# A convolution chain on one core: the number of fetched taps follows the stage, samples are turned half a tile later, ScalarE folds distances

## The chip, the core and the metric

The kernel runs on one core of a Trainium2 chip. The metric is the time of one execution in microseconds (us) on the device. The core has TensorE (PE, matrix products; PEld is its weight load), VectorE (DVE), ScalarE (ACT), GpSimd (POOL) and SyncE (SP, which here only starts transfers). They run side by side and wait for each other through semaphores.

## The reference, cut to what matters

Four layers follow each other on 32 images of 32 channels and 32 x 32 pixels, each on a normalised input and with a residual sum. The change touches the fourth, a deformable 3 x 3 convolution: each pixel computes nine sampling places, reads the picture there bilinearly, and the 9 x 32 samples go through one matrix.

```python
x = x + _L0_conv_ref(_gn(x), ...)   # patches, one of eight expert convolutions each
x = x + _L1_conv_ref(_gn(x), ...)   # convolution with mixed weights
x = x + _L2_conv_ref(_gn(x), ...)   # nearest of 512 codes
x = x + _L3_conv_ref(_gn(x), ...)   # the deformable convolution:
    off = einsum('nchw,oc->nohw', inputs, w_grid) + b_grid
    px, py = (base + koff + off + 1) * 0.5 * (W - 1)
    sampled = tap(x0, y0, wx0*wy0) + tap(x1, y0, wx1*wy0) + tap(x0, y1, wx0*wy1) + tap(x1, y1, wx1*wy1)
    out = conv(sampled, w_conv, stride 3)
```

## The kernel before, in words

The images go in eight groups of four. A group passes through a **front**: the first three layers and the sampling places of the fourth. The sampling itself is done in tiles of 128 pixels of one image, 32 tiles a group, 256 in all (N counts them), and each tile in two **halves** (J = 2N + d, d = 0 or 1). While the front of group g runs, the 32 tiles of group g - 1 are strewn between its steps by a table (`PLACE`) that gives each stage of the front a number of halves: row0, row1, row2, row3 and y five each (the expert convolution, five rows of patches), features 1, pool 4, mix 2, conv1 1, norm2 2 (the middle), scores 20 (the nearest code), spell 1, pick 1, norm3 2, rows 2, near 3 (the sampling places). So halves 50 to 74 of a group's 64 lie in row0 to y, 11 to 20 in the middle, 21 to 40 in scores, 41 to 49 in spell to near. Every engine has its instructions written out in this order and keeps to it; only semaphores join them. The last 78 halves have no front beside them (the **tail**).

Of the nine taps of a tile, six are **strung** and three **fetched**.

- A strung tap: SP spreads the tile's row places to all partitions (`zs`), ACT makes a tent function of them (`make_tent`, two Abs and one Relu), PE multiplies the tent by the picture (`strips`, L1316, three taps a half, in one of three PSUM banks), DVE multiplies by the column distances `near` (L960, into one of four `strip` buffers), and the five columns are then added up into `samp`, by DVE (L974) in rows and tail, by POOL (`add_columns`, L640, L642, L646) in scores to near, and half by half in the middle.
- A fetched tap: POOL starts an indirect transfer for it (`fetch`, L603) three tiles ahead, into one of three buffers, as soon as DVE has weighed the tile that used the buffer (L968, half d = 0).

PE then turns the samples (`turn_samples`, L1300, L1303), at the end of half 2N + 1 those of tile N - 1; it waits there for the sums, also POOL's. ACT copies them out, and every four tiles PE multiplies them by the weights (`convolve`).

POOL's order in a half with d = 1 is: first fetch for tile N + 3, column sums of the half before, the other fetches; with d = 0 only column sums. In near, POOL subtracts (L627), DVE folds (L1260) and POOL clips (L634) the column distances of the group to come.

Of the kernel before, what the change touches and what calls it, by code (L numbers as in the profile page):

```python
# [39 lines left out]
HELD = 4  # L40
DENSE = 3
STRUNG = HALVES * DENSE
FETCHED = TAPS - STRUNG
# [39 lines left out]
def build(nc, A):  # L83
    ctx = ExitStack()
    with ctx:
# [26 lines left out]
        wc = sb("wc", [PARTK, 3, C])  # L112
# [47 lines left out]
        block = sb("block", [128, IMG * TILES, STRUNG])  # L160
        rowsum_sb = sb("rowsum", [128, G0, NV])
# [3 lines left out]
        floors = sb("floors", [128, 2, IMG * TILES, FETCHED])  # L165
        rests = sb("rests", [128, 2, IMG * TILES, FETCHED])
        away = sb("away", [128, 2, IMG * TILES, FETCHED])
        share = sb("share", [128, 2, IMG * TILES * FETCHED, 2, 2])
        place = sb("place", [128, IMG * TILES * FETCHED])
        corner = sb("corner", [128, 2, IMG * TILES * FETCHED], U32)  # L170
        fetched = sb("fetched", [128, FETCHES, FETCHED, CORNERS, C])
        weighted = sb("weighted", [128, 2, CORNERS, FETCHED, C])
# [8 lines left out]
        samp = sb("samp", [128, 2, HALVES * PARTK])  # L181
        samp_t = sb("samp_t", [PARTK, SET, 3, 128])
# [77 lines left out]
        folded = sem("folded")  # L260
# [48 lines left out]

        def added_by_pool(J):  # L310
            if J >= LEFT:
                return False
            reached = (J + SHIFT) % (HALVES * GROUP_TILES) - SHIFT
            name = [name for name, (lo, hi) in PLACE.items() if lo <= reached < hi][0]
            return J % HALVES in ON_POOL.get(name, ())
# [22 lines left out]
        def _(sp):  # L338
# [18 lines left out]
            def spread_rows(N):  # L357
# [8 lines left out]
                sp.dma_start(zs[:, N % SPREADS, :],  # L366
                             bass.AP(src.tensor, src.offset + STRUNG * 128 * n, [[0, 128], [1, STRUNG * 128]])
# [64 lines left out]
            def load_slice(k, v):  # L432
# [8 lines left out]
                elif k > 0:  # L441
                    sp.wait_ge(rows_out, 16 * k)
                s = v % SLICES
# [99 lines left out]
        def _(pool):  # L543
# [10 lines left out]
            for r in range(3):  # L554
                pool.dma_start(wc[:, r, :], A["w_conv"][PARTK * r:PARTK * (r + 1), :]).then_inc(loaded_later, 16)
# [32 lines left out]
            def fetch(N, k):  # L588
                if N >= ALL:
                    return  # L590
                b, n = divmod(N, GROUP_TILES)
                t, i = divmod(n, IMG)
                if n == 0 and k == 0:
# [6 lines left out]
                if N >= FETCHES and k == 0:  # L600
                    pool.wait_ge(weighed, N - FETCHES + 1)
# [18 lines left out]
            def subtract(g):  # L620
# [5 lines left out]
                v = pos[:, 0].rearrange("p i (t k) -> p (i t) k", k=TAPS)[:, :, 0:STRUNG].unsqueeze(3)  # L626
# [4 lines left out]
            def clip(g):  # L631
                e = near[:, g % 2].rearrange("p i t d x -> p (i t d) x")
                pool.wait_ge(folded, g + 1)
                pool.tensor_scalar(e, e, 1.0, 0.0, ALU.add, ALU.max).then_inc(near_ready, 1)  # L634

            def add_columns(J):
                N, d = divmod(J, HALVES)
                y = strip[:, J % HELD]
# [4 lines left out]
                if N >= 2:  # L643
                    pool.wait_ge(samp_turned, N - 1)
                pool.wait_ge(summing, 2 * by_pool(J))
                pool.tensor_tensor(samp[:, N % 2, PARTK * d:PARTK * (d + 1)], y[:, :, 0], y[:, :, 1], ALU.add  # L646
                                   ).then_inc(summed, 1)
# [16 lines left out]
            for g in range(GROUPS):  # L664
# [23 lines left out]
                at("near", 0, 2)  # L688
                clip(g)
                at("near", 2)  # L690
# [9 lines left out]
        def _(act):  # L700
# [16 lines left out]
            def copy_samples(N):  # L717
                act.wait_ge(samp_turned, N + 1)
                act.copy(samp_t[:, N % SET], PT[0:PARTK, 0:384].rearrange("p (r n) -> p r n", r=3)).then_inc(samp_sb, 1)  # L719

            def make_tent(N, piece):
                if N >= ALL:
                    return
                if piece == 0:
                    act.wait_ge(spread_in[N % SPREADS], 16 * (N // SPREADS + 1))
                    if N >= TENTS:
                        act.wait_ge(strip_done, HALVES * (N - TENTS + 1))
                if piece < KC:
                    w = tent[:, N % TENTS].rearrange("p c d n -> p c (d n)")
# [828 lines left out]
```

## Time and profile before

| | us |
|---|---|
| median of three runs | 2029.81 |
| lowest and highest | 2021.01, 2040.14 |
| the profiled execution, its own time | 2035.5 |
| span from its first to its last instruction | 2033.7 |

Busy of the span: PE 1651.1 us (81%), DVE 1469.9 (72%), ACT 1198.8 (59%), POOL 1193.8 (59%). The mean granted TensorE clock is 0.928 of full speed. These shares are means over stages with different limits, so the stages have to be read one by one. A row of a timeline gives the start, how long it lasted, the engine, the line, the operation and, in brackets, how long the engine had been idle and what ended that.

### The profile page before, as it was taken

How to read it: one execution, taken by the hardware profiler on the slowest of the kernel's cores; microseconds unless marked ns; L12 is line 12 of the kernel's file. 1: busy time of each engine (PE TensorE's matmuls, PEld its weight loads, DVE VectorE, ACT ScalarE, POOL GpSimd, SP SyncE). 2: the span in 40 equal slices, each digit the busy share in tenths (PEclk: the TensorE clock that was granted, in tenths of full speed). 3: DMA queues.
4: the chain of work that ended last, by engine and by line, in shares of the span. 5: the costliest groups of instructions: out<-in, count | busy, mean ns of one | idle time of the engine just before them, and what ended most of it. 6: DMA issues, size and time to landing. Idle time of an engine off the chain costs nothing.

```text
span 2033.7 us, 48767 instructions
## 1 busy us (share of the span) xinstructions
PE 1651.1 (81%) x18498; PEld 1353.8 (67%) x18498; DVE 1469.9 (72%) x3155; ACT 1198.8 (59%) x1803; POOL 1193.8 (59%) x1578
## 2 busy tenths in 40 slices
PE   0238538988989798888989798888989798997998
PEld 0113336768856687667866697667866687677998
DVE  3137727887779777886779777886779857886776
ACT  0003135766657566766667575766657566665986
POOL 3000126677657756677657766677557765667664
PEclk9995569999989999999989998999989999998999
DMA  7754296568855696559855696559855696224553
GB/s 186 155 127 132 65 198 183 148 171 196 220 143 178 168 203 191 143 160 215 222 148 174 166 219 188 142 166 209 200 166 163 163 221 165 71 75 132 147 144 88
DMA packets 286460, 333.16 MB, mean 164 GB/s; under 512 B 215336, under 2 KB 225576, under 8 KB 282004
## 3 DMA queue, kind: packets, MB, share of 16 engines
q1 hardware_dynamic: 250756, 236.26, 45.0%
q0 software_dynamic: 28048, 80.41, 16.1%
q10 hardware_dynamic: 7424, 13.37, 1.9%
q8 instruction: 149, 2.44, 0.5%
q14 instruction: 83, 0.68, 0.1%
HBM read 256.45 MB, written 60.09 MB: 156 GB/s over the span
## 4 chain that ended last, share of the span: by engine, by line
PE 53%; DVE 13%; POOL 9%; issue 7%; DMA 7%; SPq 5%; DVEq 4%; ACT 2%; ACTq 0%; POOLq 0%
PE bank L1316 28%; PE bank L1415 7%; PE bank L1303 4%; POOL fetched L603 4%; PE bank L1373 4%; PE bank L1400 3%; PE bank L1300 2%; DVE code L1174 2%; DVEq L1173 2%; SPq L429 2%; SPq L447 2%; PE bank L1285 2%; DVE onehot L1181 2%; POOL strip L640 2%; POOL strip L642 1%
## 5 line engine op out<-in xcount | busy, mean ns | idle before, releaser
L603 POOL DMA_INDIRECT fetched<-row_pairs,corner x768 | 743.5, 968 | 529.7 <-DVE weighted L968 343.8
L1316 PE MATMUL bank<-picture,tent 128*128 128x160 f32 x6144 | 955.8, 310 | 4.8 <-issue 4.8
L1316 PEld LDWEIGHTS bank<-picture,tent 128*128 128x128 f32 x6144 | 877.5, 196 | 105.5 <-issue 66.2
L960 DVE TENSOR_TENSOR strip<-bank,near 128x480 f32<-128x480 f32 x512 | 333.1, 651 | 194.0 <-PE bank L1316 189.9
L730 ACT ACTIVATE tent<-zs,row_at_sb 128x768 f32<-128x768 f32 x512 | 450.8, 928 | 33.8 <-PE bank L1316 17.9
L734 ACT ACTIVATE tent<-tent 128x1536 f32<-128x1536 f32 x256 | 380.2, 1485 | 46.3 <-issue 23.4
L1415 PE MATMUL bank<-cb,xs 64*128 64x512 f32 x512 | 225.8, 700 | 26.2 <-DVE code L1174 17.6
L719 ACT COPY samp_t<-bank 96x384 f32<-96x384 f32 x256 | 119.9, 469 | 162.3 <-PE bank L1303 160.8
L1300 PE MATMUL bank<-ident_sb,samp 128*96 128x128 f32 x512 | 103.1, 285 | 124.7 <-ACT fin L715 46.7
L974 DVE TENSOR_REDUCE samp<-strip 128x96 f32<-128x480 f32 x274 | 179.0, 653 | 25.7 <-PE bank L1303 0.5
L1172 DVE MAX8 top<-bank 128x8 f32<-128x512 f32 x256 | 175.5, 686 | 28.5 <-PE bank L1415 27.8
L1174 DVE FIND_INDEX8 code<-top,bank 128x8 uint32<-128x512 f32 x256 | 176.8, 690 | 0.3 <-issue 0.3
L798 ACT COPY xs<-xn 32x128 f32<-32x128 f32 x256 | 75.6, 295 | 149.4 <-PE bank L1415 131.6
L1303 PE MATMUL bank<-ident_sb,weighted 128*96 128x128 f32 x1024 | 162.7, 284 | 0.0
L708 ACT ACTIVATE sd<-ve 128x1 f32<-128x1 f32 x32 | 6.5, 202 | 259.4 <-DVE ve L895 259.4
L1300 PEld LDWEIGHTS bank<-ident_sb,samp 128*96 128x96 f32 x512 | 61.4, 130 | 138.5 <-issue 98.7
L968 DVE TENSOR_TENSOR weighted<-fetched,share 128x384 f32<-128x384 f32 x256 | 148.1, 579 | 0.0
L1415 PEld LDWEIGHTS bank<-cb,xs 64*128 64x128 f32 x512 | 70.4, 205 | 102.0 <-issue 96.3
L640 POOL TENSOR_TENSOR strip<-strip 128x192 f32<-128x192 f32 x238 | 132.6, 557 | 5.7 <-DVE strip L960 0.9
L642 POOL TENSOR_TENSOR strip<-strip 128x96 f32<-128x96 f32 x238 | 120.1, 505 | 18.7
L1303 PEld LDWEIGHTS bank<-ident_sb,weighted 128*96 128x96 f32 x1024 | 123.2, 132 | 0.8
L646 POOL TENSOR_TENSOR samp<-strip 128x96 f32<-128x96 f32 x238 | 102.2, 429 | 35.0 <-POOL strip L642 1.3
(145 smaller groups left out, 1448.9 us busy)
## 6 DMA issues: line engine op xcount, KB each, us to landing
zs<-z_rows SPq DMA_DIRECT2D x256, 384.0 KB
picked_weights<-arena SPq DMA_DIRECT2D x15, 1800.0 KB
arena<-picked_weights SPq DMA_DIRECT2D x24, 720.0 KB
arena<-windows SPq DMA_DIRECT2D x288, 50.0 KB
arena<-xp SPq DMA_DIRECT2D x96, 136.0 KB
fetched<-row_pairs,corner POOLq DMA_INDIRECT x768
slice<-picked_weights SPq DMA_DIRECT2D x16, 720.0 KB
arena<-row_pairs SPq DMA_DIRECT2D x64, 160.0 KB, 4.9
```

What stands on the lines that cost most here:

```text
L603: pool.indirect_dma_start(fetched[:, N % FETCHES, k].rearrange("p q c -> p (q c)"), None, pairs_dram[b % 2], bass.IndirectOffsetOnAxis(ap= ...
L640: pool.tensor_tensor(y[:, :, 0:2], y[:, :, 0:2], y[:, :, 2:4], ALU.add).then_inc(summing, 1)
L730: act.activation(w[:, piece], zs[:, N % SPREADS, :], ACT.Abs, bias=row_at[:, piece:piece + 1])
L734: act.activation(w, w, ACT.Relu, bias=1.0, scale=-1.0).then_inc(tent_ready, 1)
L960: dve.tensor_tensor(y, STRIPS[J % 3][:, 0:DENSE * XW * C].rearrange("p (d c x) -> p d c x", d=DENSE, c=C), w.broadcast_to([128, DENSE, C, ...
L974: dve.tensor_reduce(samp[:, N % 2, PARTK * d:PARTK * (d + 1)], strip[:, J % HELD], AX.X, ALU.add).then_inc(samp_ready, 1)
L1172: dve.max(top[:, i, :], SCORES[n % 2][:, :])
L1174: dve.max_index(code[:, i, :], top[:, i, :], SCORES[n % 2][:, :]).then_inc(score_read, 1)
L1300: pe.transpose(PT[0:PARTK, 128 * r:128 * (r + 1)], samp[:, N % 2, PARTK * r:PARTK * (r + 1)], ident[:])
L1303: m = pe.matmul(PT[0:PARTK, 256:384], weighted[:, N % 2, q].rearrange("p k c -> p (k c)"), ident[:], start=(q == 0), stop=(q == CORNERS - ...
L1316: m = pe.matmul(STRIPS[j % 3][:, XW * C * e:XW * C * (e + 1)], tent[:, N % TENTS, c, DENSE * d + e], picture[:, b % 2, i, c], start=(c == ...
L1415: pe.matmul(SCORES[n % 2][:, :], xs2[half, i // 2, :], cb2[half, :], start=True, stop=True).then_inc(score_done, 1)
```

## The change

A tile's stage now decides. In row0 to y and scores to near, five taps are strung (three in the half d = 0, two in d = 1) and four fetched; in the middle and the tail it stays at six and three. The tent, the spread, the strips, the products, the sums and the weighing take the tile's own number of taps. POOL's order in a half with d = 1 becomes two fetches, column sums, the other fetches. Samples get three buffers in place of two, and PE turns tile N - 2 after the first half of tile N, which is one half later; the copies and `convolve` move by one half too. In near, ACT does Abs and Relu in place of DVE's fold and POOL's clip. Some scratch of the corners moves into a shared region (SP waits for it), the corners of four taps are computed, `corner_ready` is signalled after the shares, and one more 128-row copy of the weights is loaded at the start.

```diff
-FETCHED = TAPS - STRUNG
+FETCHED = 4
+TURNED = 3
+        FEWER = ('features', 'pool', 'mix', 'conv1', 'norm2', 'tail')
+        def first_fetched(N):
+            return 1 if stage_of(HALVES * N) in FEWER else 0
+        def strung(N):
+            return TAPS - FETCHED + first_fetched(N)
+        def in_half(J):
+            N, d = divmod(J, HALVES)
+            return DENSE if d == 0 else strung(N) - DENSE
...
             def fetch(N, k):
-                if N >= ALL:
+                if N >= ALL or k < first_fetched(N):
                     return
...
-            def clip(g):
-                e = near[:, g % 2].rearrange("p i t d x -> p (i t d) x")
-                pool.wait_ge(folded, g + 1)
-                pool.tensor_scalar(e, e, 1.0, 0.0, ALU.add, ALU.max).then_inc(near_ready, 1)
...
                 if d == 1:
                     fetch(N + FETCHES, 0)
+                    fetch(N + FETCHES, 1)
                 if J > 0 and added_by_pool(J - 1):
                     add_columns(J - 1)
                 if d == 1:
-                    fetch(N + FETCHES, 1)
                     fetch(N + FETCHES, 2)
+                    fetch(N + FETCHES, 3)
...
+                act.wait_ge(away_ready, g + 1)
+                e = near[:, g % 2].rearrange("p i t d x -> p (i t d x)")
+                act.activation(e, e, ACT.Abs)
+                act.drain()
+                act.activation(e, e, ACT.Relu, bias=1.0, scale=-1.0).then_inc(near_ready, 1)
...
-                for e in range(DENSE):
+                for e in range(in_half(j)):
...
-                if d == 0 and N % SET == 1 and N > SET:
+                if d == 1 and N % SET == 1 and N > SET:
                     convolve(N // SET - 1)
-                if d == HALVES - 1 and N > 0:
-                    turn_samples(N - 1)
+                if d == 0 and N > 1:
+                    turn_samples(N - 2)
```

Two places show the order. The first is POOL in near, from the subtraction on: before, and then in the change (`fetched` is a fetch, `strip` and `samp` the column sums, `near` the distances).

```order
L627 TENSOR_TENSOR near<-pos,column_at_sb 128x960
L603 DMA fetched<-row_pairs,corner 128x128
L640 TENSOR_TENSOR strip<-strip 128x96x2
L642 TENSOR_TENSOR strip<-strip 128x96
L646 TENSOR_TENSOR samp<-strip 128x96
L603 DMA fetched<-row_pairs,corner 128x128 x2
L640 TENSOR_TENSOR strip<-strip 128x96x2
L642 TENSOR_TENSOR strip<-strip 128x96
L646 TENSOR_TENSOR samp<-strip 128x96
L634 TENSOR_SCALAR near<-near 128x960
```

```order
L647 TENSOR_TENSOR near<-columns,column_at_sb 128x960
L623 DMA fetched<-row_pairs,corner 128x128 x2
L656 TENSOR_TENSOR strip<-strip 128x96x2
L658 TENSOR_TENSOR strip<-strip 128x96
L662 TENSOR_TENSOR samp<-strip 128x96
L623 DMA fetched<-row_pairs,corner 128x128 x2
L656 TENSOR_TENSOR strip<-strip 128x64x2
L658 TENSOR_TENSOR strip<-strip 128x64
L662 TENSOR_TENSOR samp<-strip 128x64
L623 DMA fetched<-row_pairs,corner 128x128 x2
```

Two fetches stand ahead of the first sums in place of one, four in a tile in place of three; the sums of the second half are of 64 in place of 96, and the clip is gone.

The second is PE from the last halves of near into row0 (`tent` rows are strips, two of them a tap; `samp` and `weighted` rows turn the samples; `slice` is the expert convolution).

```order
L1316 MATMUL bank<-picture,tent 128x160 x12
L1300 MATMUL bank<-ident_sb,samp 96x128 x2
L1303 MATMUL bank<-ident_sb,weighted 96x128 x4
L1373 MATMUL bank<-slice 32x64 x60
L1316 MATMUL bank<-picture,tent 128x160 x6
```

```order
L1343 MATMUL bank<-picture,tent 128x160 x4
L1400 MATMUL bank<-slice 32x64 x60
L1343 MATMUL bank<-picture,tent 128x160 x6
L1325 MATMUL bank<-ident_sb,samp 96x128
L1325 MATMUL bank<-ident_sb,samp 64x128
L1329 MATMUL bank<-ident_sb,weighted 128x128 x4
```

The turn that stood ahead of the expert convolution now stands behind it and one more half of strips.

## Rows read from the trace of the kernel before

**Rows 1.** The page: busy time of each engine, and the chain by engine.

```profile
PE 1651.1 (81%) x18498; PEld 1353.8 (67%) x18498; DVE 1469.9 (72%) x3155; ACT 1198.8 (59%) x1803; POOL 1193.8 (59%) x1578
...
PE 53%; DVE 13%; POOL 9%; issue 7%; DMA 7%; SPq 5%; DVEq 4%; ACT 2%; ACTq 0%; POOLq 0%
```

**Rows 2.** Windows: stretch, length, busy PE, PEld, DVE, ACT, POOL, PEclk, DMA share, GB/s.

```profile
594.00:675.00 81.00, 74.86 (x766) 53.38 (x765) 74.32 (x165) 58.17 (x107) 57.20 (x88) 1.00 0.51 152
675.00:714.00 39.00, 29.09 (x363) 27.04 (x361) 26.56 (x57) 19.54 (x27) 33.72 (x43) 0.91 0.81 196
714.00:782.00 68.00, 63.78 (x951) 60.67 (x950) 49.20 (x85) 47.85 (x58) 38.82 (x45) 0.95 0.89 201
782.00:826.00 44.00, 33.73 (x240) 25.90 (x239) 31.57 (x82) 23.48 (x34) 24.74 (x34) 0.88 0.62 180
1860.00:2033.00 173.00, 164.99 (x1431) 159.87 (x1429) 119.58 (x198) 138.74 (x164) 107.33 (x117) 0.98 0.43 123
```

**Rows 3.** POOL's waits in scores, 594 to 675: total, times, longest.

```profile
POOL fetched L603 <- DVE weighted L968: 9.9, 6, 2.2
```

**Rows 4.** POOL's waits in row0 to y, 714 to 782.

```profile
POOL fetched L603 <- DVE weighted L968: 21.2, 10, 5.1
```

**Rows 5.** Timeline of PE from near into row1.

```profile
698.72 2.74 PE L1316 MATMUL bank<-picture,tent 128*128 128x160 f32 x19
706.78 0.63 PE L1300 MATMUL bank<-ident_sb,samp 128*96 128x128 f32 x2 [5.32 <-issue]
...
708.20 3.43 PE L1373 MATMUL bank<-slice 96*32 96x64 f32 x120
...
723.60 1.95 PE L1373 MATMUL bank<-arena 96*32 96x64 f32 x120
```

**Rows 6.** Timeline of POOL in near and the start of row0.

```profile
702.22 1.60 POOL L603 DMA_INDIRECT fetched<-row_pairs,corner  x1 [0.25 <-issue]
...
706.29 0.39 POOL L646 TENSOR_TENSOR samp<-strip 128x96 f32<-128x96 f32 x1
706.65 3.42 POOL L634 TENSOR_SCALAR near<-near 128x960 f32<-128x960 f32 x1
...
716.79 0.39 POOL L646 TENSOR_TENSOR samp<-strip 128x96 f32<-128x96 f32 x1
...
718.71 0.95 POOL L603 DMA_INDIRECT fetched<-row_pairs,corner  x1 [0.31 <-issue]
719.96 0.94 POOL L603 DMA_INDIRECT fetched<-row_pairs,corner  x1 [0.30 <-issue]
```

**Rows 7.** PE's strips in row0 to y: busy and mean.

```profile
L1316 PE MATMUL bank<-picture,tent 128*128 128x160 f32 x302 | 47.1, 311 | 0.0
```

**Rows 8.** Groups by line, whole span: count, busy us, mean ns, idle before.

```profile
L730 ACT ACTIVATE tent<-zs,row_at_sb 128x768 f32<-128x768 f32 x512 | 450.8, 928 | 33.8 <-PE bank L1316 17.9 <-DMA zs<-z_rows 14.7
L640 POOL TENSOR_TENSOR strip<-strip 128x192 f32<-128x192 f32 x238 | 132.6, 557 | 5.7 <-DVE strip L960 0.9
L642 POOL TENSOR_TENSOR strip<-strip 128x96 f32<-128x96 f32 x238 | 120.1, 505 | 18.7
L646 POOL TENSOR_TENSOR samp<-strip 128x96 f32<-128x96 f32 x238 | 102.2, 429 | 35.0 <-POOL strip L642 1.3
L1300 PE MATMUL bank<-ident_sb,samp 128*96 128x128 f32 x512 | 103.1, 285 | 124.7 <-ACT fin L715 46.7 <-POOL samp L646 26.9 <-issue 26.2
L1083 DVE TENSOR_TENSOR yc<-bank,gb 128x320 f32<-128x320 f32 x40 | 19.6, 489 | 137.9 <-PE bank L1373 137.9
L960 DVE TENSOR_TENSOR strip<-bank,near 128x480 f32<-128x480 f32 x512 | 333.1, 651 | 194.0 <-PE bank L1316 189.9 <-issue 1.1
```

**Rows 9.** The weighing on DVE: shortest, median, longest.

```profile
L968 DVE TENSOR_TENSOR weighted<-fetched,share x256: 535/548/933, 292.3 to 2025.2; 128x384 f32<-128x384 f32 x128
```

**Rows 10.** Timelines: a tile's last fetch, and its weighing three tiles later.

```profile
511.88 0.94 POOL L603 DMA_INDIRECT fetched<-row_pairs,corner  x1 [0.31 <-issue]
...
519.07 0.55 DVE L968 TENSOR_TENSOR weighted<-fetched,share 128x384 f32<-128x384 f32 x1
```

More of the change, by code:

```diff
@@ L308, in build, with stage_of, fetched_by @@
             ON_POOL[name] = (0, 1)
-        def added_by_pool(J):
[L311 to L315, printed above, removed]
+        def stage_of(J):
+            if J >= LEFT:
+                return "tail"
+            reached = (J + SHIFT) % (HALVES * GROUP_TILES) - SHIFT
+            return [name for name, (lo, hi) in PLACE.items() if lo <= reached < hi][0]
+        def added_by_pool(J):
+            return J % HALVES in ON_POOL.get(stage_of(J), ())
+        FEWER = ('features', 'pool', 'mix', 'conv1', 'norm2', 'tail')
[6 more added lines that the diff above has]
+            return DENSE if d == 0 else strung(N) - DENSE
+        def fetched_by(N):
+            return sum(FETCHED - first_fetched(M) for M in range(N % FETCHES, N + 1, FETCHES))
         POOL_SUMS = [0]
@@ L687, in _ @@
                 subtract(g)
-                at("near", 0, 2)
-                clip(g)
-                at("near", 2)
+                at("near")
                 if g == 0:
@@ L718, in copy_samples @@
                 act.wait_ge(samp_turned, N + 1)
-                act.copy(samp_t[:, N % SET], PT[0:PARTK, 0:384].rearrange("p (r n) -> p r n", r=3)).then_inc(samp_sb, 1)
+                act.copy(samp_t[:, N % SET], PT[:, 0:384].rearrange("p (r n) -> p r n", r=3)).then_inc(samp_sb, 1)
             def make_tent(N, piece):
@@ new lines, in half @@
+                y = strip[:, J % HELD, 0:C * many]
+                w = near[:, b % 2, i, t, DENSE * d:DENSE * d + many].unsqueeze(2)
+                dve.tensor_tensor(y.rearrange("p (d c) x -> p d c x", d=many),
+                                  STRIPS[J % 3][:, 0:many * XW * C].rearrange("p (d c x) -> p d c x", d=many, c=C),
+                                  w.broadcast_to([128, many, C, XW]), ALU.mult).then_inc(strip_read, 1)
+                if d == 0:
+                    at, k = FETCHED * (TILES * i + t), first_fetched(N)
+                    w = share[:, b % 2, at + k:at + FETCHED].rearrange("p k x y -> p k (x y)").unsqueeze(3)
+                    dve.wait_ge(fetched_in[N % FETCHES], 16 * fetched_by(N))
+                    if N >= TURNED:
+                        dve.wait_ge(samp_turned, N - TURNED + 1)
+                    dve.tensor_tensor(weighted[:, N % TURNED, :, k:].rearrange("p q k c -> p k q c"),
+                                      fetched[:, N % FETCHES, k:],
+                                      w.broadcast_to([128, FETCHED - k, CORNERS, C]), ALU.mult).then_inc(weighed, 1)
@@ L1248, in front @@
                 dve.drain()
-                dve.scalar_tensor_tensor(out=px, in0=u, scalar=-float(BLK), in1=px, op0=ALU.mult, op1=ALU.add
+                dve.scalar_tensor_tensor(out=columns[:], in0=u, scalar=-float(BLK), in1=px, op0=ALU.mult, op1=ALU.add
                                          ).then_inc(columns_ready, 1)
@@ L1255, in front @@
                 at("rows")
-                corners(g, every[:, :, :, STRUNG:TAPS])
-                at("near", 0, 1)
-                dve.wait_ge(away_ready, g + 1)
-                e = near[:, g % 2].rearrange("p i t d x -> p (i t d) x")
-                dve.scalar_tensor_tensor(out=e, in0=e, scalar=-1.0, in1=e, op0=ALU.mult, op1=ALU.min).then_inc(folded, 1)
-                at("near", 1)
+                corners(g, every[:, :, :, TAPS - FETCHED:])
+                at("near")
             normalise(0)
@@ L1284, in convolve @@
                     for i in range(IMG):
[L1285 removed]
+                        many = strung(SET * k + i)
+                        rows = (PARTK, C * (many - DENSE), C * (TAPS - many))[r]
+                        w = wc[0:rows, 3 if rows == 128 else r, :]
+                        m = pe.matmul(PO[C * i:C * (i + 1), :], w, samp_t[0:rows, i, r, :],
                                       start=(r == 0), stop=(r == 2))
```

104 lines of the change are left out of this document (51 added, 53 removed).

## The prediction, made before the changed kernel ran

> **What bounds the kernel now.** I read the page first: PE has the most busy time, and half of the chain that ended last, but no engine is near full over the span [rows 1]. So I took one period of the program apart by stages, from the scores of one front (594 us) to the end of y in the next (782 us): 188 us, and the program has six such periods. The windows say which engine is dense in which stage [rows 2]. In scores DVE is busy 74.3 of 81 us and PE 74.9: the code search on DVE sets the pace, and strips fill PE. From spell to near (39 us) nobody is dense but POOL, 33.7 us, and more than that with the gaps between its instructions. In row0 to y PE is busy 63.8 of 68 us and sets the pace; in the tail PE is at 165 of 173.
>
> Then I looked at who has room. In scores POOL waits 9.9 us in all for a weighing, that is for a tile to be handed to it [rows 3]; in row0 to y it is 21.2 us [rows 4]; this is POOL's spare time. Near the end of near there is none left: PE has done its strips at 701.46 and stands 5.32 us until 706.78 [rows 5], when POOL's column sums (706.29 to 706.68) are there [rows 6]. POOL has then four more microseconds of distances to clip, and it is still behind at 717.18, when its last sums of near are done [rows 6].
>
> **The change part by part.**
>
> *One strung tap less, PE.* In row0 to y, 302 strip records take 47.1 us [rows 7], 0.156 us each. A tap is four records (two tents, each twice), 0.62 us. A period has 12.5 tiles there: 7.8 us less on the engine that sets the pace. In scores, PE is not alone in setting it; I count nothing.
>
> *One fetched tap more, POOL.* Two fetches behind each other start 1.25 us apart (718.71 and 719.96) [rows 6]: 1.25 us a tile. The sums of the half with two taps get shorter by nothing at least and by a third of 0.557 + 0.505 + 0.429 us, 0.50, at most [rows 8]. Doubling the elements costs 0.05 us between the first two of them, so I take 0.1, near the lower end. Net 1.15 us a tile.
>
> *What POOL has to do by when.* Scores: ten tiles, 11.5 us more, of which 9.9 us go into its idle time; it leaves scores 1.6 us later. Spell to near: four tiles' fetches stand ahead of the sums that PE stood for, 4.6 us. Those sums come at 706.7 + 1.6 + 4.6 = 712.9. PE has now, between its strips and the turn that needs them, an expert convolution (1.95 us at full clock, 3.43 behind a wait [rows 5]) and one half of strips (12 records, 1.9): it arrives at about 706, and stands some 7 us. So the wait at the end of near is not removed; it moves behind work that was to be done anyway. The next sums of POOL came at 717.18, 7.1 us after the clip ended (706.65 + 3.42 = 710.07). The clip is gone, so they come at 712.9 + 7.1 + 1.15 = 721.2; PE, which has about 4.5 us of work between the two turns, waits for them too. Behind that stand a turn, three taps, two taps and another turn, 4.4 us: the convolution of row1 starts at 725.6, against 723.6 [rows 5]. By itself the near stage therefore loses 2.0 us.
>
> *Row1 to y.* From 723.6 to 782 it took 58.4 us. Ten tiles at 0.62 are 6.2 us less: 725.6 + 52.2 = 777.8. POOL has to fetch for ten tiles from 721.4 on, four at 1.25 each, so the last fetch that a tile of y needs starts at 721.4 + 50 - 1.2 = 770.2. How long it takes to land no row tells; at least it takes something, and at most 7.2 us, since a weighing started that long after its fetch without having waited [rows 10]. That is 777.4 at most. So POOL and PE come out at the same place: **the period is 4.2 us shorter**, and POOL, whose spare time was 31 us, has next to none from scores to y. In the middle (44 us, of which POOL works 24.7 [rows 2]) it stays at three fetches and catches up.
>
> *Edits that I cost at nothing.* ACT's two folds of 960 columns take between 0.93 and 1.16 us each, from 768 columns in 928 ns [rows 8]; ACT is busy 19.5 of 39 us there [rows 2] and its tents get shorter by a sixth; if that cover went, it would be 2.3 us a front. DVE loses its own fold; its product of two taps costs 489 in place of 651 ns, by an addition of the same shape from a bank [rows 8], and its weighing of four taps rises by at most a third of 548 ns [rows 9]: together nothing, in scores, where DVE is dense. SP's new wait is for corners that DVE has done before near; behind it are queued the next slices of expert weights. The transfers: a sixth of the spread less, one fetch more. The later turn's third buffers only loosen waits. PE also stands 46.7 us in all for ACT's copy of a result [rows 8]; that copy and the turn both move by one half, and ACT is held by the same wait for a variance, so I count nothing; bounds are 0 and 47 us gained.
>
> *Sum.* Six periods at 4.2 us: 25. The first front has only some five tiles in its rows, of 0.62 each: 3.1 at most, and there transfers hold the rows; 2. The tail keeps its six taps; at its start one half of strips goes ahead of POOL's last sums, 1.6. At the end one more turn and copy stand in line, 1.5 lost. Together 27 us: 2035.5 - 27 = 2008 for the profiled execution. The median of the runs lies 5.7 us lower than the profiled execution: **2003 us**. With the sums shorter by 0.5 in place of 0.1, POOL gains 0.4 on some 25 tiles, 10 us a period at most, of which PE's own pace lets through about four: 1979. With no shorter sums it is 2.5 us a period less, 2018.
>
> **A rule against it.** Rows 9 show DVE's weighing at 548 ns in the middle and up to 933. If POOL's sums, which now run with hardly a pause, held up every weighing in scores, that would be 0.38 us on DVE's dense stage, 70 tiles, 27 us: all of the gain. The Trainium skill (SBUF — State Buffer, section Who interferes with whom) says that a VectorE instruction with two SBUF inputs and a GpSimd instruction that reads SBUF shut each other out for its whole length. The trace agrees in so far as some weighings are that long; that all would be is the rival "lock" below.
>
> **The rivals.** A measurement of this kernel can tell about 1%, 20 us, from no change.
>
> 1. *Forecast*: POOL's spare time just holds the fourth fetch; 1979 to 2018, likeliest 2003. Chance 0.45, of which 0.38 lies below 2009.5.
> 2. *POOL does not bind*: its fetches lag by up to three tiles and nobody notices, the 5.32 us go and all 7.8 stay: 13.1 x 6 = 79 less, 1951. For it: in row0 to y POOL waited 21.2 us. Against it: 12.5 tiles need 15.6 us more there, on top of what it brings late out of near. 0.12.
> 3. *Lock*, as above: 2030, no change. 0.11.
> 4. *PE at its lower clock*: the granted clock is 0.91 in spell to near [rows 2], and behind the 5.32 us the convolution took 3.43 us, against 1.95 in the next row [rows 5]. Two waits now follow each other. If the 4.4 us behind the second one run at 1.2 in place of 2.4 GHz, the period gives back 4.4 us, 26 in all: 2029. 0.15.
> 5. *Slower: POOL's queue.* From scores to y it now issues about 100 fetches in a row with no spare time. If one costs 0.1 us more in the mean than 1.25 (one took 1.60 in place of 0.95 [rows 6]), the period gets 10 us longer in place of 4.2 shorter: 35 us more, 2065. It decides from 0.04 us on; at 0.08 the loss passes 1%. For it: the chain has no other slack. Against it: the long one ran beside DVE's fold, which leaves DVE. 0.15.
> 6. The change does not act, because the stage table gives few tiles four fetches: 2030. The order shows 950 fetches in place of 768, so 182 of 256 tiles; 0.02.
>
> Faster by over 1%: 0.38 + 0.12 = **0.50**. Within 1%: 0.07 + 0.11 + 0.15 + 0.02 = **0.35**. Slower: **0.15**. The range reaches from 1975, which leaves out most of the second case, to 2045, which leaves out most of the fifth: 1 in 10 on each side. The likeliest case's own range is 1979 to 2018.
>
> **What would show it.** POOL's wait for a weighing should fall from 9.9 us in a scores stage to under 2, and from 21.2 in row0 to y to a few us; POOL's busy time over the span should rise by some 160 us. PE's wait in near should stand behind the convolution of row0, at 6 to 8 us, with a second one of about 4 us. The scores stage should keep its 81 us. Row1 to y should take 52 in place of 58 us, with DVE's weighing beginning to wait for fetches. The middle and the tail keep their times. Wrong would be: scores stages longer than 83 us (lock or queue), a period shorter by 10 us (POOL does not bind), fetches more than 1.3 us apart (queue), or a granted clock well under 0.95 in row0 to y (clock).

## The result, and the profile after

The changed kernel takes **2065.7 us** in the median of 10 runs (2047.14 to 2080.93), the kernel before 2030.46 in 10: ratio 1.0161, interval 1.0129 to 1.0193. It is slower by 1.6%, 33 us, where 2003 and "faster" were forecast. The ratio leaves out the longest run, 2080.93, which is over 1.5% above the fastest. The profiled execution has a span of 2054.3 us, before 2033.7: 21 us more, as it was 10 us under its kernel's median and that of before 5 above.

The page of the kernel after, first the busy time of each engine, then the chain of what ended last by engine [rows 1]:

```profile
PE 1615.8 (79%) x17770; PEld 1285.7 (63%) x17770; DVE 1437.5 (70%) x3148; ACT 1138.7 (55%) x1819; POOL 1334.0 (65%) x1753
...
PE 38%; POOL 16%; DVE 15%; DMA 9%; issue 9%; DVEq 5%; SPq 4%; ACT 3%; ACTq 1%; POOLq 0%
```

PE, DVE and ACT all have less work, and the span is longer, so the time went into waits. POOL has 140 us more work, and its share of the chain rises from 9 to 16%.

The groups by line (columns as in [rows 8]) that answer to those of before:

```profile
L623 POOL DMA_INDIRECT fetched<-row_pairs,corner x950 | 929.2, 978 | 416.7 <-issue 269.3 <-DVE weighted L992 143.1
L983 DVE TENSOR_TENSOR strip<-bank,near 128x480 f32<-128x480 f32 (+1 forms) x512 | 301.7, 592 | 237.6 <-PE bank L1343 233.8 <-issue 2.5
L992 DVE TENSOR_TENSOR weighted<-fetched,share 128x512 f32<-128x512 f32 (+1 forms) x256 | 171.6, 670 | 27.6 <-DMA fetched<-row_pairs,corner 27.6
L1309 PE MATMUL bank<-samp_t,wc 96*32 96x128 f32 (+2 forms) x1536 | 86.8, 321 | 62.1 <-ACT samp_t L734 62.1
L1325 PE MATMUL bank<-ident_sb,samp 128*96 128x128 f32 (+1 forms) x512 | 104.5, 288 | 85.6 <-ACT fin L730 30.1 <-issue 22.2 <-ACT samp_t L734 12.1
```

The last two lines carry the case. The turn's idle time (L1325) fell from 124.7 to 85.6 us. But L1309, the convolution of a finished set, now stands 62.1 us for ACT's copy of the turned samples, in 18 places; in the kernel before this line stood 0.6 us in all. All of PE's waits for ACT's copies of samples and results (`samp_t`, `fin`) together rise from 65.8 to 104.3 us. DVE's weighing (L992) also waits for fetches now, 27.6 us.

The windows of one period (columns as in [rows 2]): scores, spell to near, row0 to y, the middle; then the tail:

```profile
608.00:689.00 81.00, 72.36 (x726) 50.13 (x727) 73.25 (x163) 53.55 (x107) 62.88 (x94) 0.96 0.53 148
689.00:727.00 38.00, 29.32 (x345) 25.90 (x345) 22.27 (x56) 19.45 (x28) 30.96 (x44) 0.85 0.77 187
727.00:792.00 65.00, 58.93 (x903) 54.45 (x902) 46.10 (x86) 43.78 (x58) 50.31 (x55) 0.95 1.02 217
792.00:837.00 45.00, 35.46 (x233) 27.32 (x233) 31.63 (x82) 22.71 (x34) 30.65 (x41) 0.82 0.62 175
1880.00:2053.00 173.00, 166.80 (x1440) 160.91 (x1439) 122.48 (x199) 142.76 (x170) 112.31 (x122) 0.99 0.44 130
```

This period took 229 us in place of 232 [rows 2]; others did not keep the gain. From one start of scores to the next, the six periods together take 1379 us before and 1396 after, so one period doesn't tell. In row0 to y, PE has 4.9 us less work and gets 3 of them; the DMA engines' share there (their packets' summed time, so it can pass 1) goes from 0.89 to 1.02. The clock granted to PE in the middle fell from 0.88 to 0.82, and from spell to near from 0.91 to 0.85; its mean over the span fell from 0.928 to 0.891.

**Where the copy's wait comes from.** PE from 588 to 603 us in the kernel after (start, length, line, count, in brackets the idle time ahead and what ended it), the end of conv1 and norm2:

```profile
588.12 2.78 PE L1427 MATMUL bank<-arena,mix 96*32 96x512 f32 x24
590.84 1.90 PE L1343 MATMUL bank<-picture,tent 128*128 128x160 f32 x12
596.89 2.22 PE L1309 MATMUL bank<-samp_t,wc 96*32 96x128 f32 x24 [4.16 <-ACT samp_t L734]
599.04 3.57 PE L1343 MATMUL bank<-picture,tent 128*128 128x160 f32 x12
602.40 0.64 PE L1325 MATMUL bank<-ident_sb,samp 128*96 128x128 f32 x2
```

And ACT in the same stretch:

```profile
593.00 0.20 ACT L723 ACTIVATE sd<-ve 128x1 f32<-128x1 f32 x1 [6.51 <-DVE ve L916]
595.08 1.25 ACT L813 COPY xs<-xn 32x128 f32<-32x128 f32 x4 [1.88 <-DVE xn L927]
596.36 0.48 ACT L734 COPY samp_t<-bank 128x384 f32<-128x384 f32 x1
```

The samples that the convolution needs were turned by 588.2 (just ahead of this fence), and from then on the copy could have run. But ACT had reached the square root of norm2 (L723), which waits for a variance of DVE until 593.00, and then four copies that wait for DVE's normalised values. The copy starts at 596.36, 8 us late, and PE starts 0.05 us after it ends. In the kernel before, the same step looks so, first PE, then ACT:

```profile
575.70 1.24 PE L1285 MATMUL bank<-samp_t,wc 96*32 96x128 f32 x24
...
585.38 0.63 PE L1300 MATMUL bank<-ident_sb,samp 128*96 128x128 f32 x2 [4.04 <-ACT fin L715]
585.81 1.06 PE L1303 MATMUL bank<-ident_sb,weighted 128*96 128x128 f32 x4
586.66 3.41 PE L1316 MATMUL bank<-picture,tent 128*128 128x160 f32 x12
```

```profile
569.77 0.46 ACT L719 COPY samp_t<-bank 96x384 f32<-96x384 f32 x1
...
581.61 0.20 ACT L708 ACTIVATE sd<-ve 128x1 f32<-128x1 f32 x1 [8.44 <-DVE ve L895]
```

There the samples are copied 12 us ahead of the root, the convolution runs without a wait, and what stands behind the root is the copy of its result.

**Stages.** The sum over all fronts, in us, from one stage's first strip product on DVE to the next one's, in the traces ("first": ScalarE's copy put first, below):

| | before | after | copies first | rows only, first | three, first | fold alone |
|---|---|---|---|---|---|---|
| row0 to y | 424 | 447 | 443 | 454 | 460 | 417 |
| of which row1 to y | 330 | 328 | 323 | 337 | 361 | 332 |
| features to mix | 188 | 192 | 199 | 186 | 187 | 187 |
| conv1, norm2 | 126 | 134 | 111 | 111 | 117 | 123 |
| scores | 564 | 573 | 571 | 586 | 585 | 566 |
| spell to rows | 188 | 197 | 171 | 177 | 183 | 191 |
| near | 78 | 45 | 64 | 27 | 28 | 71 |
| span | 2033.7 | 2054.3 | 2024.2 | 2004.2 | 2025.0 | 2016.0 |

The later turn moves time from near into row0, so these two are read together. Each column is one execution; that of "rows only, first" was 9 us under its kernel's median.

### The profile page after: what moved, and what is told of

The parts are those of the page before. It is cut to its first block, busy times and chain, and to the rows that moved or that the text cites. A ratio compares the mean times of both kernels' runs of the same rounds, so it can differ in the third digit from the quotient of the medians.

```text
span 2054.3 us, 47516 instructions
## 1 busy us (share of the span) xinstructions
PE 1615.8 (79%) x17770; PEld 1285.7 (63%) x17770; DVE 1437.5 (70%) x3148; ACT 1138.7 (55%) x1819; POOL 1334.0 (65%) x1753
## 4 chain that ended last, share of the span: by engine, by line
PE 38%; POOL 16%; DVE 15%; DMA 9%; issue 9%; DVEq 5%; SPq 4%; ACT 3%; ACTq 1%; POOLq 0%
PE bank L1343 19%; POOL fetched L623 10%; PE bank L1442 5%; PE bank L1329 3%; DVE code L1199 3%; PE bank L1427 3%; SPq L466 2%; PE bank L1400 2%; DMA zs<-z_rows 2%; PE bank L1309 2%; POOL strip L656 2%; POOL strip L658 2%; DVEq L1198 2%; DMA y_patches<-yc 2%; PE bank L1325 2%
## 5 line engine op out<-in xcount | busy, mean ns | idle before, releaser
L623 POOL DMA_INDIRECT fetched<-row_pairs,corner x950 | 929.2, 978 | 416.7 <-issue 269.3
L983 DVE TENSOR_TENSOR strip<-bank,near 128x480 f32<-128x480 f32 (+1 forms) x512 | 301.7, 592 | 237.6 <-PE bank L1343 233.8
L745 ACT ACTIVATE tent<-zs,row_at_sb 128x640 f32<-128x640 f32 (+1 forms) x512 | 410.6, 850 | 70.6 <-PE bank L1343 34.8
L749 ACT ACTIVATE tent<-tent 128x1280 f32<-128x1280 f32 (+1 forms) x256 | 341.2, 1333 | 21.8 <-issue 1.5
L734 ACT COPY samp_t<-bank 128x384 f32<-128x384 f32 x256 | 120.7, 472 | 146.5 <-PE bank L1329 124.0
L992 DVE TENSOR_TENSOR weighted<-fetched,share 128x512 f32<-128x512 f32 (+1 forms) x256 | 171.6, 670 | 27.6 <-DMA fetched<-row_pairs,corner 27.6
L999 DVE TENSOR_REDUCE samp<-strip 128x96 f32<-128x480 f32 (+1 forms) x274 | 165.0, 602 | 25.4 <-issue 0.4
L1325 PE MATMUL bank<-ident_sb,samp 128*96 128x128 f32 (+1 forms) x512 | 104.5, 288 | 85.6 <-ACT fin L730 30.1
L1329 PE MATMUL bank<-ident_sb,weighted 128*128 128x128 f32 (+1 forms) x1024 | 161.1, 282 | 0.0
L723 ACT ACTIVATE sd<-ve 128x1 f32<-128x1 f32 x32 | 6.5, 202 | 267.7 <-DVE ve L916 267.7
L1309 PE MATMUL bank<-samp_t,wc 96*32 96x128 f32 (+2 forms) x1536 | 86.8, 321 | 62.1 <-ACT samp_t L734 62.1
L1329 PEld LDWEIGHTS bank<-ident_sb,weighted 128*128 128x128 f32 (+1 forms) x1024 | 126.4, 143 | 0.9
L1325 PEld LDWEIGHTS bank<-ident_sb,samp 128*96 128x96 f32 (+1 forms) x512 | 61.4, 128 | 101.6 <-issue 81.4
```

The lines of the kernel that those rows point to most:

```text
L623: pool.indirect_dma_start(fetched[:, N % FETCHES, k].rearrange("p q c -> p (q c)"), None, pairs_dram[b % 2], bass.IndirectOffsetOnAxis(ap= ...
L745: act.activation(w[:, piece], zs[:, N % SPREADS, 0:128 * strung(N)], ACT.Abs, bias=row_at[:, piece:piece + 1])
L749: act.activation(w, w, ACT.Relu, bias=1.0, scale=-1.0).then_inc(tent_ready, 1)
L983: dve.tensor_tensor(y.rearrange("p (d c) x -> p d c x", d=many), STRIPS[J % 3][:, 0:many * XW * C].rearrange("p (d c x) -> p d c x", d=man ...
L992: dve.tensor_tensor(weighted[:, N % TURNED, :, k:].rearrange("p q k c -> p k q c"), fetched[:, N % FETCHES, k:], w.broadcast_to([128, FETC ...
L1325: pe.transpose(PT[0:rows, 128 * r:128 * (r + 1)], samp[:, N % TURNED, PARTK * r:PARTK * r + rows], ident[:])
```

## The experiments

Letters for the parts: **T** the later turn (turn, copies and convolution by one half), **F** ScalarE's folds, **S** the fourth fetch by stage. The rest of the change (third buffers, where the corners lie, SP's wait) stays in every run. Edits are against the changed kernel. The first four runs share the kernel before at 2032.54 us, the next four at 2033.56, the last four at 2033.37.

### T and F, three fetched everywhere

```
-        FEWER = ('features', 'pool', 'mix', 'conv1', 'norm2', 'tail')
+        FEWER = tuple(PLACE) + ('tail',)
```

> Three taps fetched in every stage; the later turn and ScalarE's folds are kept. Theory Q (the fourth fetch fills POOL's queue, and the turn and the folds cost nothing): the loss goes, and with it the wait at the end of near, so 2000 to 2025 us against about 2030 before. Theory T (the later turn puts PE's convolve and turn behind ScalarE's wait for the variances, 62 and 30 us of waits in the changed kernel): 2040 to 2060, nearly all of the loss stays. POOL's waits for a weighing come back to about 10 us in a scores stage by both.

2050.98 us, ratio 1.009 (1.0061 to 1.012). Slower without any fourth fetch: the stage's decision is not all of it (theory T). PE's convolution stands 55.8 us for the copy, nearly as in the whole change.

### T alone

The edit above, with DVE's fold and POOL's clip written back.

> The later turn alone; three taps fetched in every stage, and the folds on VectorE and POOL as before. Theory Q: 2010 to 2035 us, no loss. Theory T: 2045 to 2065, with about 60 us of PE's waits for ScalarE's copies in front of convolve, as in the changed kernel.

2053.78 us, ratio 1.0098 (1.0072 to 1.0125): theory T. The folds are not it: with or without them the later turn loses 1%, and PE's convolution stands 55.8 us for the copy here too.

### S and F, the old turn

```
-                if d == 0 and N % SET == 2 and N > SET:
-                    copy_result(N // SET - 1)
-                if d == 1 and N > 1:
+                if d == 0 and N > 1:
                     copy_samples(N - 2)
+                if d == HALVES - 1 and N % SET == 1 and N > SET:
+                    copy_result(N // SET - 1)
...
-                if d == 1 and N % SET == 1 and N > SET:
+                if d == 0 and N % SET == 1 and N > SET:
                     convolve(N // SET - 1)
-                if d == 0 and N > 1:
-                    turn_samples(N - 2)
+                if d == HALVES - 1 and N > 0:
+                    turn_samples(N - 1)
```

> The turn, the copies and convolve at their old places; the fourth fetch by stage and ScalarE's folds are kept. Theory Q: 2065 us or more, since the wait for POOL's sums at the end of near is no longer put off. Theory T: 2005 to 2035, and PE's waits for ScalarE's copies in front of convolve fall from 62 us to under 5.

2075.02 us, ratio 1.0227 (1.02 to 1.0253). Theory Q. It is slower than the whole change although the convolution's wait for the copy is down to 0.6 us: the later turn, which loses by itself, covers part of what the fourth fetch costs. The parts don't add up.

### S alone

The edit above, and the folds written back.

> The fourth fetch by stage alone; the turn, and the folds on VectorE and POOL, as before. Theory Q: 2070 to 2090 us, the slowest of the four, with POOL's clip back in near. Theory T: 2020 to 2045.

2092.28 us, ratio 1.0308 (1.0281 to 1.0336), theory Q and 2 us more. Row1 to y gets 22 us shorter over all fronts (329.6 to 307.1), as forecast in sign; near gets 39 longer, scores 27, row0 14. F takes off 17 us (2092 to 2075).

### S alone, four fetched in row0 to y only

```
+        FEWER = tuple(n for n in PLACE if n not in ('row0', 'row1', 'row2', 'row3', 'y')) + ('tail',)
```

> Four fetched taps in row0 to y alone, three everywhere else; the turn and the folds as before. The run with the fourth fetch by stage alone took 22 us less than before in row1 to y and gave 27 us back in scores and 39 in near. Theory Q (POOL's queue in scores to near pays): this kernel keeps the 22 us and gives nothing back, 2000 to 2020 us against 2031 before. Theory Q2 (the fourth fetch costs its time wherever it is issued): 2030 to 2050.

2050.94 us, ratio 1.0082 (1.0052 to 1.0111). Theory Q failed: row1 to y is 15 us shorter (329.6 to 314.7), but row0 17 and near 10 longer.

### S alone, four fetched in scores to near only

```
+        FEWER = ('features', 'pool', 'mix', 'conv1', 'norm2', 'tail', 'row0', 'row1', 'row2', 'row3', 'y')
```

> Four fetched taps in scores to near alone, three everywhere else; the turn and the folds as before. Theory Q: scores and near carry the loss, 2080 to 2105 us, 60 to 70 us of it in the two stages. Theory Q2: 2045 to 2065.

2069.83 us, ratio 1.0169 (1.0134 to 1.0205): between the ranges of the two theories. With the old turn the fourth fetch loses in either place, in scores to near twice as much as in the rows (36 against 17 us).

### S alone, the fourth tap not fetched

```
         def first_fetched(N):
-            return 1 if stage_of(HALVES * N) in FEWER else 0
+            return 1
...
         def strung(N):
-            return TAPS - FETCHED + first_fetched(N)
+            return TAPS - FETCHED + (1 if stage_of(HALVES * N) in FEWER else 0)
```

One tap is missing from the sums of the tiles in question.

> The fourth fetch by stage alone, but the fourth tap is neither fetched nor weighed: five taps are strung and three fetched where the stage says so, and one tap is missing from the result. Against the run with the fetch, 2092 us, the difference is what the fourth fetch and its weighing cost. Theory Q: 1975 to 2005 us, with scores back at 81 us and POOL's waits in it back at 10 us. If the strung taps themselves, fewer on PE, cost by a lower granted clock (theory C): 2020 to 2060.

2003.76 us, ratio 0.9834 (0.9799 to 0.9868). That is theory Q. Against S alone, by the medians, the fetches and their weighing cost 88 us (96 by the ratios); against before, one strung tap less on these tiles is worth 30 (34).

### The change, with ScalarE's copy ahead of its wait

```
-                if d == 1 and N > 1:
-                    copy_samples(N - 2)
...
                 if d == 0:
                     make_tent(N + 2, 0)
                     make_tent(N + 2, 1)
+                    if N > 1:
+                        copy_samples(N - 2)
```

The same copy goes to the end of the half before: what lies between the two places is ACT's work of the front, its waits among it.

> The changed kernel, but ScalarE copies the samples of tile N - 2 at the end of half 2N in place of the start of half 2N + 1, so that the copy stands ahead of its wait for a variance where a front's step lies between the two halves. Theory T (the later turn costs by these waits): PE's wait for the copies in front of convolve falls from 62 us to under 15, and the time by 15 to 30 us, to 2035 to 2050. Theory Q alone: no change, 2060 to 2070.

2028.85 us (12 runs), ratio 0.9978 (0.9949 to 1.0007). By the ratios 1.0161 and 0.9978 this place in ACT's queue is worth 1.83%, **37 us: all of the loss and a little more** (some 9 us either way); theory T had 15 to 30. PE's waits for ACT's copies of samples and results fall from 104.3 to 55.9 us. PE in the same stretch as above (start, length, as before):

```profile
574.48 2.78 PE L1427 MATMUL bank<-arena,mix 96*32 96x512 f32 x24
577.19 1.90 PE L1343 MATMUL bank<-picture,tent 128*128 128x160 f32 x12
579.02 1.33 PE L1309 MATMUL bank<-samp_t,wc 96*32 96x128 f32 x24
580.28 1.90 PE L1343 MATMUL bank<-picture,tent 128*128 128x160 f32 x12
584.39 0.39 PE L1325 MATMUL bank<-ident_sb,samp 128*96 128x128 f32 x2 [2.22 <-ACT fin L730]
```

From the mix to the turn it is 9.9 us in place of 14.3. The wait went, and convolution and strips behind it took 3.2 us at a granted clock of 1.00, in place of 5.8 at 0.50. What now binds stands in this kernel's chain and in PE's waits for the whole span (total, times, longest):

```profile
PE 32%; POOL 24%; DMA 11%; issue 10%; DVE 10%; SPq 6%; DVEq 3%; ACT 2%; ACTq 1%; POOLq 0%
```

```profile
PE bank L1325 <- ACT fin L730: 48.3, 18, 5.4
PE bank L1325 <- POOL samp L662: 38.0, 12, 4.7
PE bank L1325 <- DVE samp L999: 16.0, 7, 3.0
...
PE bank L1309 <- ACT samp_t L734: 5.7, 4, 3.5
```

POOL, and PE's wait for POOL's sums at 38.0 us (9.3 in the kernel after, 26.9 before [rows 8]). The late copy had covered POOL's lateness; this is read from these waits, no run shows it by itself. One of the twelve is at the end of near, as were the 5.32 us before [rows 5]:

```profile
690.77 2.88 PE L1343 MATMUL bank<-picture,tent 128*128 128x160 f32 x20
698.35 0.63 PE L1325 MATMUL bank<-ident_sb,samp 128*96 128x128 f32 x2 [4.69 <-POOL samp L662]
698.77 1.06 PE L1329 MATMUL bank<-ident_sb,weighted 128*128 128x128 f32 x4
```

### Copy first, three fetched everywhere

Both edits: that of the first run and that of the last one.

> As the changed kernel, with ScalarE copying a tile's turned samples ahead of the wait for a variance (as in the run with copies first), and three taps fetched for every tile, so no stage decides anything. Theory A (the later turn is sound once the copy stands ahead of the wait, and the fourth fetch is what costs the rest): PE's convolution no longer waits for ScalarE's copy (under 5 us in place of 62), scores takes 560 to 566 us over all fronts, spell to rows at most 180, and the time is 2005 to 2020, under the kernel before by 0.7 to 1.4%. Theory B (the later turn costs by itself, by holding three tiles in flight, and the copy was only a part): 2030 to 2050. Theory C (the fourth fetch pays once the copy is right): not faster than the run with copies first, 2029.

2025.36 us (12 runs), ratio 0.996 (0.9931 to 0.9989). It lies between the ranges of theories A and B, and theory C is not ruled out. The convolution's wait fell to 8.2 us (A: under 5), but scores took 585 us, not 560 to 566, and spell to rows 183, not at most 180. Against copies first, 0.9978, the fourth fetch is not to be told from nothing: 3.7 us, within both intervals.

### Copy first, four fetched in row0 to y only

> As the run with copies first, but four taps are fetched for tiles of row0 to y alone and three everywhere else, scores and near too. Theory A (each fourth fetch costs about as much as the strung tap that it replaces, and in scores more): between the run with three everywhere and the run with copies first, 2012 to 2028, row1 to y at 310 to 325 us over all fronts. Theory C (the fourth fetch pays in the rows, where POOL waited 21 us for weighings, and only scores spoils it): under the run with three everywhere by 5 to 20 us, 1995 to 2010.

2014.69 us (10 runs), ratio **0.992** (0.9889 to 0.9951). It is 11 us under three everywhere (within some 5 us, from runs side by side), and 14 under copies first. That is theory C's difference (5 to 20), though not its time; theory A's interval holds the time, but not its place between the two, nor row1 to y (337, not 310 to 325). So with the later turn the fourth fetch gains in the rows, and gives it back in scores to near. POOL's queue leaves the chain, here this kernel's:

```profile
PE 37%; DVE 19%; DMA 12%; SPq 11%; issue 7%; DVEq 6%; ACT 5%; ACTq 1%; POOL 1%; POOLq 0%
```

And its windows, scores, spell to near, row0 to y, the middle:

```profile
589.00:673.00 84.00, 74.92 (x771) 54.37 (x770) 74.08 (x164) 58.66 (x108) 57.78 (x90) 0.98 0.54 156
673.00:701.00 28.00, 25.70 (x357) 23.99 (x356) 24.16 (x56) 17.94 (x26) 23.05 (x31) 1.00 0.72 180
701.00:773.00 72.00, 61.61 (x903) 56.10 (x903) 47.04 (x87) 45.62 (x61) 55.99 (x63) 0.91 1.01 219
773.00:815.00 42.00, 33.41 (x241) 24.88 (x233) 30.63 (x82) 23.66 (x35) 27.34 (x36) 0.92 0.67 187
```

Spell to near takes 28 us in place of 38, at a granted clock of 1.00 in place of 0.85. The rows take 72 us, more than before, since they begin with work that near did.

### Copy first, the fourth tap not fetched

The edit above that leaves it out (one tap is missing from those sums), and the copy first.

> As the run with copies first, but the fourth tap of a tile is neither fetched nor weighed where the stage would fetch it, and no strung tap stands in for it: one tap is missing from the sum there. It prices the fourth fetch in the kernel whose copies stand first. Theory A: the fetch costs 30 us or more here too (before the later turn it was 88), 1960 to 1999, with scores at 555 or less and row1 to y at 305 or less. Theory D (the third buffers of the later turn hide the fetch, and clock and waits of ScalarE and PE are the rest): within 12 us of the run with copies first, 2017 to 2029.

1981.47 us, ratio 0.9759 (0.9716 to 0.9802): theory A by the time, but scores (566) and row1 to y (336) are not as low as it said. The fetches cost 2028.9 - 1981.5 = 47 us here (44 by the ratios), in place of 88 with the old turn and no folds; the strung taps that they replace are worth 2025.4 - 1981.5 = 44 (41). **The trade is even**, within the noise.

### F alone

The edit of the first run, and the old turn put back as in S and F.

> Of the change only ScalarE's folding of the distances; turn, buffers and three fetched taps are as in the kernel before. Both theories: it takes POOL's clip of 3.4 us and DVE's fold out of near and puts two activations of about 1 us each on ScalarE. Theory A (POOL's queue sets the end of near): near shorter by up to 3.4 us a front, 20 to 27 us over all fronts, 2005 to 2015. Theory E (PE and the pictures set it, and POOL's slack is spent elsewhere): 2025 to 2040, no change.

2019.35 us (12 runs), ratio 0.9928 (0.9901 to 0.9954). Between the two theories: near is 8 us shorter over all fronts, row0 9. It is as fast as the run with four fetched in row0 to y only, at 0.992, with three fetches and the old turn. The third buffers are in this run too, against what the expectation says, and no run has them without F or another part. That F is what gains is borne out by S with and without it, 17 us; behind the late copy it is worth nothing that shows (T with and without it, 3 us).

## Why the prediction was wrong

**The step that failed** stands under the edits costed at nothing: the later turn's third buffers "only loosen waits", and "that copy and the turn both move by one half, and ACT is held by the same wait for a variance, so I count nothing; bounds are 0 and 47 us gained". The buffers loosen DVE's and POOL's waits. But the turn, the copy and the convolution move by one half along queues that have other things in them. Before, the copy of these samples and the convolution that reads them stood ahead of the square root; by one half later the copy is behind it, and behind four copies that wait for DVE as well. PE, which stood there for the copy of a result (46.7 us in all [rows 8]), now stands for samples, with more of its own work behind the wait: convolution and strips, at the low clock (5.8 us against 3.2). The strips ran so behind the old wait too (3.41 us); new there is the convolution, 2.22 us in place of 1.24. The wait that I took for the same one holds something else. The bounds left out a loss, though the price was in the rows: 46.7 us in 14 places is 3.3 us each. And the second set of places, norm3, I didn't look for: there PE stood 3.10 us at 696.65, behind that stage's root at 696.03.

**The other 23 us.** From the forecast of -27 to the measured +33 is 60; the copy is 37 of it. The rest lies in terms that were each a little too kind. By the ratios, F is worth -14; T with its copy first, added to F, about +6; S, added to both, about +4; together -4.5, the run with copies first. Each share is uncertain by 5 to 8 us, and F's holds the third buffers and the rest too. The shares also hang on the order: the copy's place is worth 37 us in the whole change and 26 with three fetched (1.009 to 0.996). S costs 63 us alone, 61 on top of F, 14 on top of T and F, and 4 once the copy stands first: the later turn covers most of what the fetch costs.

My period of 4.2 us less, read apart, was three terms: the strung tap 7.8, the clip that leaves POOL 3.4, and against them the fetch, 7.0. Six times, that is 47, 20 and 42. Measured: 44 for the strung tap, 14 for the clip with ACT's folds in its place, 47 for the fetches. So the sizes were near, but the strung tap and the fetch cancel, and nearly did on paper: 47 against 42, 5 us of gain, where 4 of loss were measured. With F 6 less than booked, T 6 where nothing stood, and 2 booked for the first front and the ends, that is the 23; it adds up, but with terms as uncertain as that it is a bookkeeping and no proof. Most of the 25 us that I booked for the fourth fetch were the clip's. The places were not right either: 44 and 47 are for all 182 tiles, where I gave the strung tap nothing in scores and got it all from the rows.

The rate of the fetches was as forecast, 1.26 us from start to start. POOL in spell to near, start and length, in the kernel after:

```profile
718.95 0.96 POOL L623 DMA_INDIRECT fetched<-row_pairs,corner  x1
720.21 0.96 POOL L623 DMA_INDIRECT fetched<-row_pairs,corner  x1 [0.30 <-issue]
721.19 0.54 POOL L656 TENSOR_TENSOR strip<-strip 128x192 f32<-128x192 f32 x1
721.81 0.46 POOL L658 TENSOR_TENSOR strip<-strip 128x96 f32<-128x96 f32 x1
722.41 0.40 POOL L662 TENSOR_TENSOR samp<-strip 128x96 f32<-128x96 f32 x1
```

**Row1 to y**, forecast at 6.2 us less a period, 37 in six, came out at 2 (329.6 to 327.5). With turn and folds as they are, the fourth fetch does shorten it: by 22 us in S alone, by 11 on top of F, by 21 in the whole change (348.5 with three fetched, the first run), by 24 with the copy first and four in the rows only. The later turn lengthens it, by 17 us on top of F and by 29 with its copy first, where near gets 42 shorter; how much of that is work moved, no run separates. And DVE begins to wait for fetches, all of it in these rows: none in before, 24.6 us in S alone, 22.4 in S and F, 27.6 in the whole change. S alone:

```profile
DVE weighted L994 <- DMA fetched<-row_pairs,corner: 24.6, 14, 3.5
```

In before the DMA engines had a share of 0.89 in the rows [rows 2], and I had counted "a sixth of the spread less, one fetch more" as nothing. The fetches' queue (packets, MB, share of 16 engines) in row0 to y, before, 714 to 782:

```profile
q0 software_dynamic: 1120, 2.30, 13.7%
```

and after, 727 to 792:

```profile
q0 software_dynamic: 1511, 3.09, 21.0%
```

And what DVE waits for in this stretch of the kernel after (total, times, longest):

```profile
DVE strip L983 <- PE bank L1343: 8.6, 6, 3.8
DVE weighted L992 <- DMA fetched<-row_pairs,corner: 8.3, 3, 3.5
```

Three waits of a weighing, 8.3 us, are more than the 6.2 to be gained in this period; the mean of six is 4.6. ACT's tents wait longer for the spread as well, 34.1 us over the span against 14.7 [rows 8], but not for the fourth fetch: it is 12.9 in S alone, 32.3 in T alone and 30.0 in F alone. How much of a fetch's lateness is a late issue by POOL and how much the fuller DMA engines, no run separates.

**What would show it**, point by point. POOL's wait for a weighing: 9.9 to 3.0 us in scores (forecast under 2), 21.2 to none in row0 to y: nearly right. POOL's busy time: +140 us; the 160 was more than its own prices give. The wait behind row0's expert convolution, forecast at 6 to 8 us: the turn does not stand there, since POOL's sums end at 722.81 and PE comes to it at 726.75; PE stands 1.68 us ahead of the strips before it, for nothing that the profile names, and 1.89 us for POOL's sums ahead of the convolution. The second wait, forecast at 4, is 2.56 us, for DVE's sums. Weighings that wait for fetches: right, and dearer than thought. Scores: 81 us in the period shown, 564 to 573 over seven, two of them over the 83 that was to be a sign of being wrong (83.6 and 83.7); not kept. The tail: 173 in both, right. The middle: not kept, features to norm2 314 to 326; it is here that the copy stands. "Four more microseconds" of clipping were 3.42. In the fifth rival the period would get 5.8 us longer, not 10; its 35 us are right.

**The rivals.** 2065 was the time of the fifth, POOL's queue, and that the number fits is chance: its dearer fetches did not come (1.26 us apart, 978 ns each against 968), and S costs no more than some 4 us once the copy stands first. It has one thing right: POOL's share of the chain, 24% when the copy no longer covers it, and 1% where four are fetched in the rows alone. The lock: in scores, where it was to cost most, the weighings (shortest, median, longest) are

```profile
L992 DVE TENSOR_TENSOR weighted<-fetched,share x10: 670/680/681, 612.2 to 687.3; 128x512 f32<-128x512 f32 x10
```

ten of the same length, while POOL works 62.88 of the 81 us: nothing holds them up there. Over all seven scores 3 of 70 take longer than 800 ns, in the kernel before 12 of 70, at a shorter usual length (548 ns). The lower clock is where the rival looked for it: behind the 1.68 us the granted clock is 0.50 from 723.39 to 728, and strips take 3.57 us there in place of 1.90. But it is 0.50 behind the old wait as well (706.7 to 711.6), so hardly anything more is lost by it there; it has its part behind the copy's wait, in the middle and in norm3.

Open: why T beyond F costs some 6 us with the copy first; row0 to y is 35 us longer than before there, scores 20, spell to near 56 shorter, and whether this is work moved or waits, no run separates. Nor does one tell for certain whether it is T or F that lets the rows' fetch pay (with neither it lost 17 us): S as a whole costs as much with F as without (61 and 63 us), which speaks for T, but the fold with the old turn and the fourth fetch in the rows was not run.

## What to carry to other kernels

When a step moves by a place, go along the queue of each engine that takes part and write down what it passes: a wait that it now stands behind is paid by whoever needs the step. One copy behind an unrelated wait cost 37 us here. And price an exchange between engines by itself, apart from the edits that come with it: most of the gain forecast for the fourth fetch was that of the clip that left with it.

## What was not expected of the hardware

The fetch's price is not in POOL's row alone. A fourth fetch is 0.96 us of POOL, 1.26 with the pause behind it, so 182 are 229 us at most; it ended up as 47 us of time with the later turn and its copy first, and as 88 with the old one. And the same 24 matmuls of a convolution took 2.22 us behind a wait of 4.16 (granted clock 0.50, the level of 1.2 GHz) and 1.33 where PE had not stopped (1.00, 2.4 GHz); 12 matmuls of strips took 3.57 and 1.90.
